# Attention stage: one PSUM bank for all projections and turns, four for the maxima, extra matmuls at the stage edges, and a reordered opening

**Profiler page.** One profiled execution on the slowest core, in us unless ns is written; L12 is line 12 of the kernel. 1 busy time (PEld: TensorE's weight loads), 2 busy tenths in 40 slices (PEclk: granted clock), 3 DMA queues, 4 the chain that ended last, 5 costly groups with the idle time before them and its releaser, 6 DMA issues. The chain is left out here.

```text
span 2285.6 us, 32443 instructions
## 1 busy us (share of the span) xinstructions
PE 2086.0 (91%) x9932; PEld 1151.5 (50%) x9987; DVE 1263.3 (55%) x3272; ACT 1113.7 (49%) x2048; POOL 778.4 (34%) x1013
## 2 busy tenths in 40 slices
PE   6797799995999999999999999999859999999995
PEld 2475466663233233333334333334248888888884
DVE  5455623311777766766677777787864532112125
ACT  2233311211689888888866666666612222222233
POOL 3210233335122122223345544545233334333443
PEclk9898999997899999999999999999979999999997
DMA  5325534435333234333344345344136666676784
GB/s 182 122 102 187 162 89 111 110 71 114 100 104 83 82 104 114 98 94 67 72 90 94 70 92 90 81 95 94 44 110 188 190 178 191 191 194 191 213 267 123
DMA packets 229504, 283.28 MB, mean 124 GB/s; under 512 B 42920, under 2 KB 191656, under 8 KB 227304
## 3 DMA queue, kind: packets, MB, share of 16 engines
q1 hardware_dynamic: 207656, 251.50, 39.3%
q0 software_dynamic: 20736, 29.15, 7.3%
q10 hardware_dynamic: 960, 0.79, 0.2%
HBM read 179.53 MB, written 63.30 MB: 106 GB/s over the span
## 5 line engine op out<-in xcount | busy, mean ns | idle before, releaser
L2478 ACT ACTIVATE att_prob<-att_ps 128x512 f32<-128x512 f32 x1024 | 587.5, 596 | 225.3 <-PE att_ps L2318 167.9
L2673 DVE CUSTOM_DVE_ANT_0 att_junk<-att_pm,bias 128x512 bf16<-128x512 f32 x512 | 332.8, 684 | 162.2 <-PE att_pm L2301 161.9
L2669 DVE TENSOR_REDUCE att_tops<-att_pm 128x1 f32<-128x512 f32 x512 | 332.8, 680 | 118.6 <-PE att_pm L2301 116.2
L1529 POOL DMA_INDIRECT sum<-exL_ys,exL_put x106 | 177.1, 1671 | 397.6 <-DVE exL_ys L1731 216.3
L2336 PE MATMUL att_po<-att_prob,att_vals 128*32 128x512 f32 x2048 | 275.5, 610 | 3.0 <-ACT att_prob L2478 1.0
L2301 PE MATMUL att_pm<-att_kstack,head_qstack 96*128 96x512 bf16 x512 | 203.8, 400 | 13.2 <-DMA head_qstack<-att_q 8.8
L2318 PE MATMUL att_ps<-att_qstack,att_kstack 99*128 99x512 bf16 x512 | 195.9, 386 | 18.1 <-ACT att_prob L2478 5.3
L2318 PE MATMUL att_ps<-head_qstack,att_kstack 99*128 99x512 bf16 x512 | 196.0, 383 | 10.3 <-ACT att_prob L2478 2.5
L2301 PE MATMUL att_pm<-att_kstack,att_qstack 96*128 96x512 bf16 x512 | 195.9, 383 | 5.1 <-DVE att_tops L2673 2.5
L1622 ACT ACTIVATE exL_hid<-exL_ph,head_b 128x256 f32<-128x256 f32 (+1 forms) x160 | 73.1, 457 | 196.0 <-PE exL_ph L1580 195.2
L1622 ACT ACTIVATE exL_hid<-exL_ph,exL_b 128x256 f32<-128x256 f32 (+1 forms) x152 | 70.9, 467 | 189.7 <-PE exL_ph L1580 189.4
(11 more groups left out here) (435 smaller groups left out, 3294.7 us busy)
## 6 DMA issues: line engine op xcount, KB each, us to landing
head_qstack<-in_L_W SPq DMA_DIRECT2D x40, 1024.0 KB, 5.3
exL_w<-in_L_W SPq DMA_DIRECT2D x38, 1024.0 KB, 5.3
early_w<-in_L_W SPq DMA_DIRECT2D x16, 1024.0 KB, 5.4
outs<-att_outT SPq DMA_DIRECT2D x62, 256.0 KB, 2.0
att_qstack<-att_q SPq DMA_DIRECT2D x192, 64.0 KB, 3.2
att_kstack<-att_k SPq DMA_DIRECT2D x96, 128.0 KB, 5.1
head_qstack<-att_q SPq DMA_DIRECT2D x180, 64.0 KB, 3.2
att_kstack<-kstack SPq DMA_DIRECT2D x32, 256.0 KB, 5.7
```

Of the source, the lines that this page charges most:

```text
L1529: pool.indirect_dma_start(out=sums[0], out_offset=bass.IndirectOffsetOnAxis(ap=put[slot][:, c:c + 1], axis=0), in_=ys[slot][:, c, :], in_o ...
L2478: act.activation(prob[i % PROBS][:], ps[i % 2][:], ACT.Exp, scale=SCALE).then_inc(s["p_ready"], 1)
L2669: ins = dve.tensor_reduce(tops[g % 2][:, j, t:t + 1], pm[i % TOPS][:], AX.X, ALU.max)
L2673: ins = dve.tensor_tensor_reduce(junk[:, i % TOPS, :], pm[i % TOPS][:], G["bias"][0][:, t, :], 1.0, -BIG / 2, ALU.add, ALU.max, tops[g % 2 ...
```

**Old kernel.**

| | before |
|---|---|
| median of 3 executions | 2281.51 us (2279.7 to 2287.91) |
| profiled execution, its own time | 2287.81 us |
| its span | 2285.6 us |
| mean granted TensorE clock | 0.965 |
| PE busy | 2086.0 us, 91% |
| PEld busy | 1151.5 us, 50% |
| DVE busy | 1263.3 us, 55% |
| ACT busy | 1113.7 us, 49% |
| POOL busy | 778.4 us, 34% |

**Computes.**

```python
x = x + _L0_xattn_ref(_layernorm(x), ctx_1024, ctx_1024, ...)   # attention-free layer
x = x + _L0_ffn_ref(_layernorm(x), ...)                          # experts, tokens chosen by expert
x = x + _L1_xattn_ref(_layernorm(x), ctx_1024, ctx_1024, mask_SxS2_bk0, ...)
x = x + _L1_ffn_ref(_layernorm(x), ...)

def _L1_xattn_ref(query, key, value, attn_mask, Wq, Wk, Wv, Wo):  # 16 heads of 16
    logits = jnp.einsum('bhqd,bhkd->bhqk', q, k) * SCALE
    masked = jnp.where(mask, logits, -1000000000.0)
    weights = jax.nn.softmax(masked, axis=-1)
    ...
    out = jnp.einsum('bhqk,bhkd->bqhd', weights, v)
    return out.transpose(0, 2, 1, 3).reshape(...) @ Wo.T

def _L1_ffn_ref(x, ...):
    x = x + _layernorm(_attention(x, Wq, bq, Wk, bk, Wv, bv, Wo, bo), ln1_g, ln1_b)
    x = x + _layernorm(_moe(x, gate_w, gate_b, W1, b1, W2, b2), ln2_g, ln2_b)   # top 2 of 8 experts
    return x
```

**Patch.**

`pj` becomes one bank that serves both kinds of jobs, and each job also waits until the other kind's jobs before it are copied out. `TOPS` goes from 3 to 4; for the fourth maximum bank the elementwise result of the fused reduction is written back into the bank itself. Some jobs move in the table. `keep_warm` adds matmuls of the identity with itself into a bank that is not in use, at the end of the early experts, in the opening, in the last batch and in the close. The all-ones rows of the key stacks are written by VectorE, not GpSimd, and in the opening the first queries' copies are issued ahead of the values, x and the second half of the keys. Five blocks are opened with `no_gpsimd_drain=True`.

```diff
--- before.py
+++ after.py
@@ -109,6 +109,14 @@
     eng.nop(nofuse=True)
 
 
+def keep_warm(pe, G, bank, n):
+
+    copies = bank.shape[-1] // P
+    for _ in range(n):
+        pe.matmul(bank.rearrange("p (c k) -> p c k", c=copies), G["identb"][:],
+                  G["identb"][:].unsqueeze(1).broadcast_to([P, copies, P]), start=True, stop=True)
+
+
 class Chain:
 
 
@@ -202,7 +210,7 @@
                                    start=m == 0, stop=m == DC - 1)
             return mm
 
-        with nc.Block() as block:
+        with nc.Block(no_gpsimd_drain=True) as block:
 
             @block.sync
             def _(sp):
@@ -1398,7 +1406,7 @@
             return t[:, b * CB:(b + 1) * CB, :]
 
         W1, W2, b1d, b2d = (a[f"{tag}_{n}"] for n in ("W1", "W2", "b1", "b2"))
-        with nc.Block() as block:
+        with nc.Block(no_gpsimd_drain=early is not None) as block:
 
             @block.sync
             def _(sp):
@@ -1608,6 +1616,8 @@
                     pe.wait_ge(xgT_ready, past(tiles + 1))
                     for u in range(4 * (B - LATE), 4 * B):
                         kv.unit(pe, u)
+                    pe.wait_ge(ys_ready, past(begins(tiles)))
+                    keep_warm(pe, G, po[0][:], 96)
                 else:
                     run(pe, tile)
 
@@ -1789,7 +1799,7 @@
 LAG = HG + 2
 VW = HD + 1
 VROW = H * VW + 32 - VW
-TOPS = 3
+TOPS = 4
 
 
 PIECES = {"k": 2, "q": 2, "v": 2, "y": 2, "l": 2}
@@ -1802,23 +1812,26 @@
 
 def job_table(prev_self, next_self):
 
-    jobs = [(7, "d", "neg1"), (24, "d", "neg2"), (39, "d", "neg3")]
+    jobs = [(7, "d", "neg1"), (24 if next_self is None else 27, "d", "neg2"), (39, "d", "neg3")]
     if next_self is None:
         jobs += [(52, "d", "out2")]
     if prev_self is None:
-        jobs += [(40, "a", "fold0+")]
+        jobs += [(42, "a", "fold0+")]
     if next_self is not None:
         jobs += [(11, "a", "turn0+"), (13, "a", "turn1+"), (55, "d", "neg0+")]
     if next_self:
-        jobs += [(15, "a", "k0+"), (18, "a", "q0+"), (31, "a", "k1+"), (34, "a", "q1+"), (40, "a", "v0+"), (43, "a", "v1+")]
+        jobs += [(15, "a", "k0+"), (18, "a", "q0+"), (30, "a", "k1+"), (33, "a", "q1+"), (41, "a", "v0+"), (44, "a", "v1+")]
     elif next_self is False:
         jobs += [(15, "a", "q0+"), (33, "a", "q1+")]
     if prev_self is not None:
-        jobs += [(18, "d", "y0-"), (21, "d", "y1-")]
+        y0 = 18 if next_self is None else 21
+        jobs += [(y0, "d", "y0-"), (y0 + 3, "d", "y1-")]
     if prev_self:
         u0, u1 = (47, 50) if next_self is None else (49, 52)
         jobs += [(u0, "a", "u0-"), (u1, "a", "u1-"), (57, "d", "logits-")]
-    return sorted(jobs)
+    jobs = sorted(jobs)
+    assert all(a[0] + job_pieces(a[2]) < b[0] or a[2][:4] == "neg1" for a, b in zip(jobs, jobs[1:])), jobs
+    return jobs
 
 
 Batch = namedtuple("Batch", "rows self_ number")
@@ -1867,6 +1880,12 @@
 
     def at(self, step):
         return [(k, n, step - begin) for begin, k, n in self.jobs if begin <= step < begin + job_pieces(n)]
+
+    def others(self, bank, name):
+
+        begin = next(b for b, _, n in self.jobs if n == name)
+        other = {"a": "d", "d": "a"}[bank]
+        return self.base(other) + len([n for b, k, n in self.jobs if k == other and b < begin])
 
     def done(self, step, bank):
         return [n for begin, k, n in self.jobs if begin + job_pieces(n) == step and k == bank]
@@ -1962,7 +1981,7 @@
         outT, rec = [st.sb(f"outT{i}", [P, S]) for i in range(2)], st.sb("rec", [P, CB, HG])
         attT, den, sums = st.sb("attT", [P, DC, S]), st.sb("den", [P, S]), st.sb("sums", [P, HC * S // P])
         att = den[:].rearrange("p (t d) -> p t d", t=CB)
-        junk = st.sb("junk", [P, TOPS, S], BF16)
+        junk = st.sb("junk", [P, TOPS - 1, S], BF16)
         bias = {n: st.sb(f"b{n}", [P, DC]) for n in "qk"}
         bv, bo = st.sb("bv", [P, DC]), st.sb("bo", [P, D])
 
@@ -1978,7 +1997,7 @@
         pm = [st.ps(f"pm{i}", [P, S]) for i in range(TOPS)]
         ps = [st.ps(f"ps{i}", [P, S]) for i in range(2)]
         po = st.ps("po", [P, S])
-        pj = {bank: st.ps("pj" + bank, [P, S]) for bank in "ad"}
+        pj = dict.fromkeys("ad", st.ps("pj", [P, S]))
         names = ["loaded", "cut0", "cut1", "ordered", "stacked0", "stacked1", "behind0", "behind1",
                  "m_ps", "m_done", "neg_ready", "neg_in", "s_ps", "p_ready", "pv_done", "o_saved", "job_a", "job_d",
                  "free_a", "free_d", "vchain", "pchain", "cleared", "vals_in", "keys_in0", "keys_in1", "x_in1",
@@ -2049,9 +2068,9 @@
                 st.set_semaphores(sp)
                 head.st.set_semaphores(sp)
 
-                def load_keys(batch, par):
-
-                    for o in range(DC):
+                def load_keys(batch, par, halves=range(DC)):
+
+                    for o in halves:
                         for begin, first, n in ((0, 0, 2), (2, 0, 2), (4, 2, 1), (5, 0, 1)):
                             assert K_TERMS[begin:begin + n] == tuple(range(first, first + n))
                             sp.dma_start(stack["k"][par][16 * begin:16 * (begin + n), o * HC:(o + 1) * HC, :],
@@ -2108,11 +2127,12 @@
                                  ).then_inc(head.prob_stored if rows == B - 1 else s["prob_stored"], 16)
 
                 def before(w):
-                    load_keys(w.next, 0)
+                    load_keys(w.next, 0, (0,))
+                    fill(w, 0, 0)
+                    fill_group(sp, 0, 0, 1, 0, QUEUED)
                     load_values(w.next, 0)
                     load_x(1)
-                    fill(w, 0, 0)
-                    fill_group(sp, 0, 0, 1, 0, QUEUED)
+                    load_keys(w.next, 0, (1,))
                     fill(w, 0, 1)
                     fill_group(sp, 0, 1, 1, 0, QUEUED)
                     negatives(0, 0, w.index("d", "neg0+"))
@@ -2234,9 +2254,11 @@
                                            start=m == 0, stop=m == DC - 1)
                     return mm
 
-                def job(of, bank, name, index, piece=None):
+                def job(of, bank, name, index, piece=None, others=0):
 
                     pieces = range(2) if piece is None else (piece,)
+                    if 0 in pieces and others:
+                        pe.wait_ge(s["free_" + {"a": "d", "d": "a"}[bank]], past(others))
 
                     kind, i = name[:-1] if name[-1] in "+-" else name, 0
                     kind, i = (kind, 0) if kind == "logits" else (kind[:-1], int(kind[-1]))
@@ -2341,11 +2363,15 @@
                     pe.wait_ge(s["cross_in"], past(32))
                     for name in BEFORE["a"]:
                         job(w.next, "a", name, w.index("a", name))
+                    keep_warm(pe, G, po[:], 10)
                     for n in range(ROUND):
                         max_step(w.next, 0, 0, n)
-                    job(w.next, "d", "neg0+", 0)
+                        keep_warm(pe, G, po[:], 1)
+                    keep_warm(pe, G, po[:], 8)
+                    job(w.next, "d", "neg0+", 0, others=len(BEFORE["a"]))
                     for n in range(ROUND):
                         max_step(w.next, 0, 1, n)
+                        keep_warm(pe, G, po[:], 1)
 
                 def batch(w, par):
                     pe.wait_ge(s["free_a"], past(w.base("a")))
@@ -2355,6 +2381,9 @@
                                 max_step(w.me, par, g + 2, n)
                             elif not w.last:
                                 max_step(w.next, 1 - par, g - 2, n)
+                            elif (g, n) == (NG - 1, 0):
+                                pe.wait_ge(s["m_done"], past((w.b + 1) * PER))
+                                keep_warm(pe, G, pm[0][:], 18)
                             score_step(w.me, par, g, n)
                             if (n - LAG + 1) % HG == 0:
                                 if n >= LAG - 1:
@@ -2368,7 +2397,7 @@
                                     pe.wait_ge(s["att_ready"], past(halves_before(w.prev, 0) + DC))
                                 if piece == 0 and name == "logits-":
                                     pe.wait_ge(s["free_a"], past(w.index("a", "u1-") + 1))
-                                job(w.of(name), bank, name, w.index(bank, name), piece)
+                                job(w.of(name), bank, name, w.index(bank, name), piece, w.others(bank, name))
                             if w.last and (g, n) == (NG - 1, 4):
                                 count_head()
 
@@ -2380,6 +2409,8 @@
 
                 def list_head():
                     for k in range(r.SLABS):
+                        if k == r.SLABS - 1:
+                            keep_warm(pe, G, ps[0][:], 14)
                         pe.wait_ge(s["listed"], past(2 * (k + 1)))
                         for i in range(HEAD_SLAB):
                             mm = pe.matmul(pm[2][:, 0:2 * HEAD_COLS], r.hot_low[k][:, i, :],
@@ -2390,7 +2421,8 @@
                 def behind(last, after):
```

(20 more changed lines are left out.)

**After the run.** The kernel now needs 0.54% more time.

The change made the kernel slower: 2294.56 us (median of 8, 2289.12 to 2300.28) against 2280.87 us before (median of 8). The ratio is 1.0054, 95% interval 1.0040 to 1.0069. The forecast was 2263 us, in a range of 2249 to 2281.

The account below looks back on a forecast made before the run. The prediction took TensorE, almost back to back in the steady part (262.96 of 277 us), as the bound, so the gain lay in the edges: 2281.5 - 11 (opening) - 7 (close) = 2263 us, range 2249 to 2281.

Parts of the forecast that it names:

- a few tenths of a microsecond each: Attention batches: each projection, turn and transposed maximum waits this long for earlier jobs' copies, together eating the 7 us gained.
- the middle is a draw: Steady attention batches, from 600 us on: the fourth bank's gain and the new copy waits cancel, within about 6 us.
- A fourth bank can win at most the 7 us of waits for the maxima: Attention batches: it removes only TensorE's waits for the maxima, 4.2 + 2.8 us over sixteen batches.
- The strongest way to the other side: Single bank couples both engines' copies, VectorE lags: 60 us added, less 18 gained, 2323 us; chance of slower 0.14.
- The opening wins 11 us: Attention's opening: fills moved, queries copied earlier, TensorE nearer full clock, scores started sooner, drain left out; 11 us gained.
- the terms named for it: Opening: 2.5 us from fills, 4 from queue order, 3 from clock, 1 from score start, perhaps 1 from the drain.
- the 1 us put down for the drain: Opening: leaving out the drain gains perhaps 1 us.
- to an idle VectorE: Opening: two all-ones fills of 6.92 us each leave GpSimd for a VectorE with nothing to do, gaining 2.5 us.
- The close, the first expert tile and the last batch win 6 to 7 us: End of attention and start of experts: full clock and added matmuls gain 6 to 7 us, with 1 us around it.
- since the added matmuls fall into waits: First expert tile and last batch: the added matmuls fill waiting time, so about 2 us more is gained.
- half of 7.42 us and 2 more: Close: half of TensorE's 7.42 us at clock 0.50 goes; about 2 us more in first expert tile and last batch.

**Why the prediction was wrong.**

The main cause of the slower time is one place, the value projection at step 41 of six self batches; before, it came at step 40 and in another bank. It now goes to the bank in which the turned maxima of step 39 still stand, and VectorE copies those only about 4 us after TensorE made them. TensorE rests 2.0 us, the granted clock then stands at 0.50 for 3.4 us, and the batch is 3.5 us longer: 12.1 us of waits and about 10 us of lost clock. With the two value projections alone moved two steps later, the kernel took 2277.8 us and not 2294.6. The step costs without the single bank too: with two banks for the jobs and three for the maxima under the new table, 2289.5 us with the values at steps 41 and 44 and 2275.7 at 40 and 43. The middle of the change alone (single job bank, fourth maximum bank, new table) took 2301.9 us; its edges alone (extra matmuls, reordered opening, fills on VectorE, blocks without drain) took 2271.4, against 2281 before.

Point by point:

- **The waits for the other engine's copies are "a few tenths of a microsecond each", and "the middle is a draw".** This step failed. It read the spacing of the table in steps of TensorE and took VectorE to be in the same step. The rows that were read for it, 7 us of waits for the maxima, say how often TensorE waits for VectorE when it has other work in between, not how far VectorE is behind. VectorE's own timeline of before has the answer: the turned maxima made at 1301.83 us were copied at 1305.52. The middle cost 20.1 us.
- **A fourth bank can win at most the 7 us of waits for the maxima.** This held: in the trace of the change none of these waits is left in the self batches, the cross batches gained 0.2 us each over before, and with three maximum banks under the single job bank the median was 2299.4 us, 4.8 more than with four.
- **The strongest way to the other side: 0.3 us of wait at each of some 200 jobs, 2323 us.** The mechanism was named, the size was not: there are seven such waits and not 200, 15 us in all, and each brings a stretch at half clock that the sum did not have. That stretch is nearly half of the price.
- **The opening wins 11 us.** The mechanism held in the main (the terms named for it add up to 11.5). Against the kernel with the middle alone, whose opening is the old one, the first exponential comes 9.0 us sooner (576.9 against 585.9 us). The passage from block to block gave more than the 1 us put down for the drain: from the last normalisation of x to VectorE's first work of attention it was 4.1 us before and 0.4 after, though no run takes the drain alone. Moving the fills "to an idle VectorE" had a price that the sum did not have. The two fills hold VectorE until 556.08 us, and the first maximum, from a matmul at 552.97, is reduced only at 556.12, 3.15 us later, against 0.76 with the middle alone. From the first maximum matmul to the first exponential it is so 24.0 us, and 22.7 with the middle alone.
- **The close, the first expert tile and the last batch win 6 to 7 us, "since the added matmuls fall into waits".** This step failed; by its own terms, half of 7.42 us and 2 more, it was also 5.7 and not 7. Behind a rest the added matmuls run at half clock, last up to twice as long (ten took 4.43 us in the close and 2.32 in the opening) and run past the end of the wait. The 18 in the last batch ran for 6.2 us and put off the scores by 4.9. With the edges alone the same 18 took 4.05 us at full clock and ended before the maxima landed, so they cost only behind the single bank's wait of 2.9 us. The change as a whole is 9.6 us ahead of the kernel with the middle alone at the start of the last batch, 4.6 ahead at its step 48, and 4.5 ahead at the first expert tile: the close won nothing. (From there to the end the change's trace is 2.4 us shorter, but that of the change without the 18 matmuls, with the same close, only 0.3.) It shows in the close's timeline:

```profile
1691.49 5.34 PE L116 MATMUL att_ps<-identb 128*128 128x512 bf16 x24
1697.95 0.63 PE L2239 MATMUL att_pj<-ident,att_yn 128*128 128x128 f32 x4 [1.12 <-POOL att_yn L2610]
...
1700.79 3.59 PE L2306 MATMUL att_pj<-att_gw,att_uT 128*128 128x8 f32 x16 [0.67 <-ACT att_uT L2470]
1704.23 4.43 PE L116 MATMUL att_ps<-identb 128*128 128x512 bf16 x10
1709.07 0.98 PE L1576 MATMUL exL_pt<-ident,bias 128*128 128x128 f32 x4 [0.41 <-PEq L2058]
```

The 24 matmuls ran at full speed ahead of the turns, but the clock fell at 1699.6 us, so the router's matmuls took 3.59 us as before (3.58), and ten more at half clock stood between them and the first expert tile: 4.7 us from the router's last matmul to that tile, 2.9 before.

The sum of the parts, 10.4 us won and 20.1 lost, gives 9.7; the whole measured 13.7. The 4 us between are of the size of what the 18 matmuls do in the last batch only when edges and middle meet. From the batch's first exponential to that of step 48 it is 45.1 us before, 44.9 with the edges alone (with the 18), 44.9 with the middle alone (without them), 49.8 in the change, and 45.1 in the change without them. By the medians, leaving them out wins only 1.3 us (2293.3 against 2294.6), less than these few executions can tell, so the share in the 4 us is shown in the traces and not in the times.

What stays open: with two job banks and three maximum banks under the new table the median is 2289.5 us, and 15.5 us of that (by the ratios) come back when the values are at step 40 again. Both traced executions of that kernel took 2275 us. One has no rest at step 41; the other has a rest of 1.24 us in two of six self batches, TensorE waiting for a maximum bank of the late VectorE, and these batches are 3.1 and 1.6 us longer. So the way in which the step costs there is shown; that the slower executions have this rest in most batches is argued.

**What to carry to other kernels.**

Before two engines share a buffer, read in the consumer's own timeline how long after the write the copy really happens, at its busiest step, rather than the spacing of the schedule or the waits of a design that does not need the copy. A single rest of 2 us on TensorE cost nearly twice its length here by the clock behind it, so either put matmuls that need nothing in front of the late operand, as the two banks of before did, or move its user two steps on, as the run that won 16.8 us did. Matmuls added to hold the clock belong where it is still at 1.00, as in the run with the edges alone; behind a rest they ran at half speed and outlasted the wait that they were to fill. And an engine that is idle when work is moved to it may be needed before that work ends.

**What the runs showed of the hardware.**

- VectorE's f32 normalisation of y (128x256) took 0.41 us with GpSimd idle (four from 1691.52 us in the trace of the change) and 1.33 to 1.39 us in the batches where a whole two-input GpSimd pass of about 1.16 us fell into it. The first of each four there began in the middle of such a GpSimd pass and took 0.46 us, so an overlap alone did not slow it. A two-input VectorE pass over 128x768 took 0.96 us alone and 3.02 us beside GpSimd. The three slow normalisations ahead of the copy are 2.7 us longer than three of 0.46, by this estimate most of VectorE's 4 us of delay. The Trainium skill, "GPSIMD Engine Reference", Specifications, states that GpSimd's SBUF interfaces are shared with VectorE, with contention for VectorE instructions in a perf mode of two ports or with two SBUF inputs; the two-input passes of the trace agree, and in which mode the normalisation runs is not shown.
- The same kernel can go either way at such a place: with two job banks the second and third normalisations took 0.40 and 0.64 us in the self batches without a rest, and 1.39 and 1.33 us in the two batches with one.
- The all-ones fill, 3x8192 bf16, shows 6.88 us on VectorE and 6.92 on GpSimd, but VectorE's two fills start 8.54 us apart (540.66 and 549.20 us). The Trainium skill, "VectorE: DVE Perf Modes", Zero memsets can be issued as uint32 (trn2), says that a memset takes one cycle per element whatever the type; the two starts agree with that at the 0.96 GHz that the page's Specifications give (8.53 us, an estimate).
- A rest of 2.0 us was followed in all six self batches by 3.4 us at clock 0.50; TensorE was busy 1.28 of the 3.30 us in which it lay. With two job banks a rest of 1.24 us was followed by 3.4 us at 0.50 in one batch (busy 2.15 of 3.60 us) and by none in another (2.05 of 3.50). The change's self batches 10 to 14 take 71.7 us each, every one with its drop; in the trace of before, with batches of 67.9 us, two had a drop and were 1.1 and 1.6 us longer.
- The traced execution need not be like the others: two of the kernel with two job banks and the new table took 2275.2 and 2275.4 us, nine others of it 2286.0 to 2292.6; with the single job bank and three maximum banks it was 2288.9 against 2298.3 to 2304.7. The trace alone would have called the first of these two kernels faster than before (2280.7 us).
